# Fifteen tiles of a gather moved from GpSimd to single-row fetches by SyncE in a graph layer

## The chip, the cores and the metric

The kernel runs on one core of one Trainium2 chip. Its five engines are TensorE (PE, matrix products into PSUM), VectorE (DVE), ScalarE (ACT), GpSimd (POOL) and SyncE (SP). Each has an instruction stream of its own, and they meet through semaphores. Transfers are carried by 16 DMA engines; SyncE, ScalarE and GpSimd can issue them, and all gathers by an index are issued by GpSimd. The metric is the time of one execution on the device, in microseconds; a median of several runs is compared.

## The reference

A graph layer over 12500 nodes of 64 features and 200000 edges, sorted by target, with 64 relations. The relations' weights come from 64 bases:

```
W = einsum('rb,bio->rio', comp, basis)
msg = node_feats[src] * norm
s = segment_sum(msg, etype * N + dst)        # per relation and target
h = relu(einsum('rni,rio->no', s, W) + bias)
res = relu(node_feats @ res_w.T + res_b)
y = h + res                                   # then batch norm over the nodes
out = layernorm(x + batchnorm(y))             # layer norm over the features
```

## The kernel before

The edges stand in 1563 tiles of 128. Two ways lead from an edge's source row to its target's sum.

The *table way*, for 1043 tiles: a table in HBM holds x[node] @ W[relation] for every node and relation. For each tile GpSimd gathers 128 rows of it with one indirect DMA (L436) into one of 16 slots; four tiles are a group. TensorE multiplies a tile's rows by a selection matrix that VectorE made (L871), which adds the edges of equal target, and sums the four tiles of a group in PSUM (L500, `sum_group`). VectorE adds the window to h (L886). A slot comes free when its group has been summed, so group n waits for group n - 4 (L429).

The *direct way*, for the first 520 tiles: the rows of x themselves are gathered, and W is applied after the sum. TensorE multiplies a tile's rows by a matrix that selects by target and relation (L523, `sum_pair`), ScalarE copies the result out of PSUM (L690), and `transform` (L537) applies the relations' weights.

The program has three stages. In the first, to about 650 us, TensorE computes the table, 98 node tiles of four units, ScalarE and VectorE copy the units out of PSUM, and SyncE stores them to HBM (L322). Beside that GpSimd gathers the 520 direct tiles in batches of five (L394), and SyncE stores each batch to HBM as `x_direct` (L327), because the SBUF that holds a batch is a ring of six. SyncE's order is fixed: the four stores of tile t, then the store of batch t + 3, up to tile 97 and batch 100; batches 101 to 103 follow at the end. GpSimd runs through its 520 gathers, then waits until every store of the table has landed (L402 to L403), reads two mode flags (`modes`, L296 and L297, one register each) and begins on the table.

In the second stage a loop of 65 turns runs on each engine. One turn sums four groups of the table way (16 tiles) and four pairs of the direct way (8 tiles), applies `transform` to the pairs of the turn before and computes a chunk of the residual product. For each pair SyncE loads two tiles from `x_direct` (L351) into `direct_x`, one buffer for each q; it waits until the pair of the turn before has been summed. VectorE reads the windows' places into registers (L878): four from `base_row` and eight from `direct_base_row` a turn.

The third stage, from about 1984 us, is batch norm and layer norm.

The lines around the change are these, of SyncE and of TensorE:

```
wait(sp, pairs_summed, QUADS * (i - 1) + q + 1)
sp.dma_start(direct_x[:, q, :],
             x_direct[:, bass.ds((i * DIRECT_PER_TURN + q * PAIR) * F, PAIR * F)]
             ).then_inc(direct_loaded[q], 16)
```

Of the kernel before, what the change touches and what calls it, by code (L numbers as in the profile page):

```python
# [33 lines left out]
P = 128  # L34
N_NODES = 12500
N_EDGES = 200000
F = 64
# [5 lines left out]
NODE_TILES = -(-N_NODES // P)  # L43
# [6 lines left out]
GROUP = 4  # L50
# [3 lines left out]
QUADS = 4  # L54
# [7 lines left out]
DIRECT_TILES = TURNS * DIRECT_PER_TURN  # L62
FIRST_GROUP = DIRECT_TILES // GROUP
BATCH = 5
BATCHES = DIRECT_TILES // BATCH
RING = 6
RING_AT = 2 * ROW
ROWS_AT = RING_AT + RING * BATCH * F
# [6 lines left out]
ZERO_COLUMNS = 2048  # L75
RES_CHUNKS = TURNS - 1
RES_NODES = NODES_PADDED // RES_CHUNKS
assert DIRECT_TILES % (GROUP * BATCH) == 0 and BATCHES >= NODE_TILES and RES_NODES * RES_CHUNKS == NODES_PADDED
assert 0 <= GROUPS - FIRST_GROUP - TURNS * QUADS < QUADS

WINDOW = 128
# [24 lines left out]
def gnn_program(nc, x_rows, x2T, src_cols, type_cols, dst_cols, dst_flat, weight_cols, basis2, compT,  # L106
# [5 lines left out]
    with ctx:  # L112
        def sb(name, shape, dt):
            return ctx.enter_context(nc.sbuf_tensor(name, shape, dt))

        def sem(name):
            return ctx.enter_context(nc.semaphore(name))
# [43 lines left out]
        wide_select = w_high[:, :].bitcast(f32).rearrange("p (k n) -> p k n", k=GROUP)  # L161
        wide_iota = w_mid[:, 0:2 * WIDE].bitcast(f32)

        w_pairs = sb("w_pairs", [P, REL_PAIRS, F], f32)

        x_hm = sb("x_hm", [P, 2, P], bf16)
# [54 lines left out]
        direct_gathered = [sem(f"direct_gathered_{s}") for s in range(RING)]  # L221
        direct_stored = [sem(f"direct_stored_{s}") for s in range(RING)]
        direct_loaded = [sem(f"direct_loaded_{q}") for q in range(QUADS)]
        pair_selected = sem("pair_selected")
        pairs_summed = sem("pairs_summed")
        pairs_evacuated = sem("pairs_evacuated")
# [61 lines left out]
        def wait(engine, semaphore, value):  # L288

            if not isinstance(value, int) or value > 0:  # L290
                engine.wait_ge(semaphore, value)
# [12 lines left out]
        @block.sync  # L304
        def _(sp):
            sp.dma_start(direct_src[:, 0:FIRST_COLUMNS], src_cols[:, 0:FIRST_COLUMNS]).then_inc(s_direct_first, 16)
            sp.dma_start(basis_sb, basis2).then_inc(s_basis, 16)
            sp.dma_start(xT[:, 0:2 * P], x2T[:, 0:2 * P]).then_inc(s_x, 16)
            sp.dma_start(type_i, type_cols).then_inc(s_edges, 16)
            sp.dma_start(dst_i, dst_cols).then_inc(s_edges, 16)  # L310
            sp.dma_start(row_index[:, :], src_cols).then_inc(s_edges, 16)
            sp.dma_start(xT[:, 2 * P:NODES_PADDED], x2T[:, 2 * P:NODES_PADDED]).then_inc(s_x_rest, 16)
            sp.dma_start(dst_rows, dst_flat[0:GP * GJ * GE].rearrange("(p n) -> p n", p=GP)).then_inc(s_rows, 16)
            sp.dma_start(dst_last, dst_flat[GP * GJ * GE:N_EDGES].unsqueeze(0)).then_inc(s_rows, 16)
            sp.dma_start(dst_direct, dst_flat[0:DIRECT_TILES * P].rearrange("(p n) -> p n", p=TURNS)).then_inc(s_rows, 16)
# [13 lines left out]

            for b in range(AHEAD):  # L330
                store_direct(b, b, 0)
            with sp.Fori(0, NODE_TILES // RING) as lap:
                for s in range(RING):
                    store_tile(RING // 2 * lap + s // 2, s % 2)
                    store_direct(RING * lap + s + AHEAD, (s + AHEAD) % RING, lap + (s + AHEAD) // RING)
            for t in range(NODE_TILES // RING * RING, NODE_TILES):
                store_tile(t // 2, t % 2)
                store_direct(t + AHEAD, (t + AHEAD) % RING, (t + AHEAD) // RING)
            for b in range(NODE_TILES + AHEAD, BATCHES):
                store_direct(b, b % RING, b // RING)  # L340

            table_stored(sp)
            for s in range(RING):
                sp.wait_ge(direct_stored[s], 16 * len(range(s, BATCHES, RING)))
            group_span, direct_span = modes(sp)
            with sp.If((group_span < WINDOW) & (direct_span < NARROW)):
                def load_direct(i):
                    for q in range(QUADS):

                        wait(sp, pairs_summed, QUADS * (i - 1) + q + 1)  # L350
                        sp.dma_start(direct_x[:, q, :],  # L351
                                     x_direct[:, bass.ds((i * DIRECT_PER_TURN + q * PAIR) * F, PAIR * F)]
                                     ).then_inc(direct_loaded[q], 16)

                load_direct(0)
                with sp.Fori(1, TURNS) as i:
                    load_direct(i)

            for b, (n0, m, k) in enumerate(BLOCKS):
                sp.wait_ge(z_ready_even if b % 2 == 0 else z_ready_odd, b // 2 + 1)  # L360
                sp.dma_start(out[n0:n0 + m * k, :].rearrange("(p k) f -> p (k f)", k=k),
                             z_buf[0:m, b % ZS, 0:k * F]).then_inc(z_stored[b % ZS], 16)
            for s in range(ZS):
                sp.wait_ge(z_stored[s], 16 * len(range(s, len(BLOCKS), ZS)))
# [100 lines left out]
        def _(pe):  # L465
# [47 lines left out]

            def sum_pair(n, i, q):

                pe.wait_ge(pair_selected, n + 1)
                pe.wait_ge(direct_loaded[q], 16 * (i + 1))
                wait(pe, pairs_evacuated, n - 1)
                bank = (QUADS + q % 2) * BANK
                half = KEYS // 2  # L520
                for j in range(PAIR):
                    for parity in range(2):
                        last = nc.tensor.matmul(  # L523
                            psum[parity * F:(parity + 1) * F, bank + j * half:bank + (j + 1) * half],
                            direct_x[:, q, j * F:(j + 1) * F],
                            pair_select[:, q % 2, j, parity * half:(parity + 1) * half],
                            start=True, stop=True)
                last.then_inc(pairs_summed, 1)
# [23 lines left out]
            with pe.If((group_span < WINDOW) & (direct_span < NARROW)):  # L552
                def both(i):
                    for q in range(QUADS):
                        n = QUADS * i + q
                        sum_group(q, i, narrow(q), WINDOW, n + 1, n + 1)
                        if q < 2 and not (isinstance(i, int) and i == 0):
                            transform(i - 1, q)
                        sum_pair(n, i, q)

                both(0)
                with pe.Fori(1, TURNS) as i:
                    both(i)
                    res_chunk(i)
                for n in range(TURNS * QUADS, GROUPS - FIRST_GROUP):
                    sum_group(n % QUADS, n // QUADS, narrow(n % QUADS), WINDOW, n + 1, n + 1, **tail(FIRST_GROUP + n))
                transform(TURNS - 1, 0)
                transform(TURNS - 1, 1)
# [40 lines left out]
        def _(act):  # L609
# [72 lines left out]
            with act.If((group_span < WINDOW) & (direct_span < NARROW)):  # L682
                def evacuate_pair(n, i, q):
                    act.wait_ge(pairs_summed, n + 1)
                    if q == 0:

                        wait(act, transformed, i)
                    bank = (QUADS + q % 2) * BANK
                    columns = PAIR * NARROW
                    nc.scalar.copy(  # L690
                        pair_sums[:, :, q * columns:(q + 1) * columns].rearrange("p r (j n) -> p r j n", j=PAIR),
                        psum[:, bank:bank + BANK].rearrange("p (j r n) -> p r j n", j=PAIR, n=NARROW),
                    ).then_inc(pairs_evacuated, 1)

                def pairs(i):

                    for q in range(QUADS):
                        evacuate_pair(QUADS * i + q, i, q)

                pairs(0)  # L700
                with act.Fori(1, TURNS) as i:
                    pairs(i)
                    evacuate_res(i)
            with act.Else():
# [443 lines left out]
```

## Time and profile before

| | |
|---|---|
| median of 3 runs | 2061.82 us (2056.61 to 2063.22) |
| the profiled execution | 2059.87 us, of which the span of its instructions is 2058.0 us |
| GpSimd busy | 1534.8 us (75% of the span), 1597 instructions |
| TensorE busy | 1582.6 us (77%), matmuls pipelined |
| VectorE, ScalarE busy | 1107.8 us (54%), 420.7 us (20%) |
| mean granted TensorE clock | 0.876 of full speed |
| HBM traffic | 81.84 MB read, 225.77 MB written |

A busy share is a mean over three stages with different limits, so the span is read by stage. The chain that ended last says which engine's work was waited for from the last instruction back. In the timelines a row gives the start in us from the span's beginning, the duration, and in brackets how long the engine stood idle before it and what ended that. A name with a q at its end (SPq, POOLq) is the engine's instruction sequencer, which can be ahead of the engine; for SyncE it is all there is.

### The profile page before, as it was taken

To read this page: it belongs to the slowest core of one execution; us is meant where nothing else is said; L and a number is where in the kernel's file an instruction comes from. 1 tells how busy PE (TensorE), PEld (TensorE's weight loads), DVE (VectorE), ACT (ScalarE), POOL (GpSimd) and SP (SyncE) were. 2 spreads that over 40 slices of the span, in tenths; PEclk is the share of its full clock that TensorE was granted. 3 is DMA by queue.
4 is the path that set the end of the run, shared out by engine and by line. 5 is a ranking of instruction groups with operands and counts; after the bars stand their busy time and mean duration, and the time that the engine had idled before them with its cause. 6 is when DMAs were issued, how large, how long until landed. Compare 5 with 4: busy or idle time off the path is not lost.

```text
span 2058.0 us, 39101 instructions
## 1 busy us (share of the span) xinstructions
PE 1582.6 (77%) x11264; PEld 1026.9 (50%) x11264; DVE 1107.8 (54%) x3162; ACT 420.7 (20%) x585; POOL 1534.8 (75%) x1597
## 2 busy tenths in 40 slices
PE   4898999999993777777677767878777778787854
PEld 2333433333331555655565556656555566565644
DVE  5756766656663554454545555444445454544447
ACT  4333333333331111111111111111111111111133
POOL 7777777777777777777777777777777777777763
PEclk8999999999997899899987998787899977878777
DMA  9999999999997122111211212121211111111101
GB/s 338 347 407 395 400 397 398 403 397 399 393 392 266 40 39 40 37 40 39 40 38 40 39 39 40 37 40 37 40 39 39 39 40 37 40 38 39 38 18 63
DMA packets 163355, 308.07 MB, mean 150 GB/s; under 512 B 38533, under 2 KB 85580, under 8 KB 162990
## 3 DMA queue, kind: packets, MB, share of 16 engines
q1 hardware_dynamic: 111969, 255.67, 32.0%
q0 software_dynamic: 50016, 51.30, 12.8%
q10 hardware_dynamic: 1338, 0.79, 0.1%
q14 instruction: 25, 0.20, 0.0%
q8 instruction: 7, 0.11, 0.0%
HBM read 81.84 MB, written 225.77 MB: 149 GB/s over the span
## 4 chain that ended last, share of the span: by engine, by line
POOL 52%; issue 24%; SPq 8%; DMA 6%; PE 5%; DVE 4%; ACT 0%; DVEq 0%; POOLq 0%; ACTq 0%
POOL gathered_rows L436 43%; POOL h_arena L394 10%; SPq L322 6%; DMA message_table<-y_stage 4%; SPq L327 2%; PE psum L603 1%; PE psum L537 1%; PE psum L485 1%; DMA row_index<-src_cols 1%; PE psum L486 1%; PE psum L487 1%; DVE y_stage L1042 1%; DMA gathered_rows<-message_table,row_index 1%; DVE y_stage L818 1%; PE psum L500 0%
## 5 line engine op out<-in xcount | busy, mean ns | idle before, releaser
L436 POOL DMA_INDIRECT gathered_rows<-message_table,row_index x1043 | 1004.4, 963 | 317.8 <-issue 315.4
L500 PE MATMUL psum<-y_stage,gathered_rows 128*64 128x128 f32 x2086 | 423.2, 314 | 355.1 <-DMA gathered_rows<-message_table,row_index 317.8
L394 POOL DMA_INDIRECT h_arena<-x_rows,direct_src x520 | 498.9, 959 | 158.8 <-issue 153.3
L500 PEld LDWEIGHTS psum<-y_stage,gathered_rows 128*64 128x64 f32 x2086 | 250.9, 151 | 541.4 <-DMA gathered_rows<-message_table,row_index 447.3
L690 ACT COPY y_stage<-psum 128x512 f32<-128x512 f32 x260 | 152.4, 586 | 1162.5 <-PE psum L537 609.3
L886 DVE TENSOR_TENSOR h_arena<-h_arena,psum 64x128 f32 x261 | 73.1, 280 | 540.0 <-PE psum L500 537.5
L523 PE MATMUL psum<-y_stage 128*64 128x256 f32 x2080 | 359.6, 437 | 0.0
L485 PE MATMUL psum<-w_lowhigh,x_hl 128*128 128x512 bf16 x784 | 300.4, 383 | 66.3 <-DVE x_hl L800 32.0
L818 DVE COPY y_stage<-psum 128x1024 f32<-128x1024 f32 x196 | 239.5, 1225 | 190.7 <-DMA message_table<-y_stage 122.6
L537 PE MATMUL psum<-y_stage,w_pairs 128*64 128x64 f32 x4160 | 330.8, 252 | 0.0
L537 PEld LDWEIGHTS psum<-y_stage,w_pairs 128*64 128x64 f32 x4160 | 329.2, 167 | 0.3 <-issue 0.3
L486 PE MATMUL psum<-w_mid,x_hm 128*128 128x512 bf16 x784 | 299.8, 382 | 0.0
L487 PE MATMUL psum<-w_high,x_hm 128*128 128x512 bf16 x784 | 299.4, 382 | 0.0
L871 DVE TENSOR_SCALAR y_stage<-node_iota,dst_key,weight 128x128 f32<-128x128 f32 x1044 | 289.9, 346 | 0.5 <-DVE h_arena L854 0.5
L893 DVE TENSOR_SCALAR y_stage<-key_iota,direct_key,weight 128x512 f32<-128x512 f32 x520 | 277.6, 557 | 17.7 <-issue 15.7
L643 ACT COPY y_stage<-psum 128x1024 f32<-128x1024 f32 x196 | 198.2, 1012 | 402.9 <-DMA message_table<-y_stage 333.6
L523 PEld LDWEIGHTS psum<-y_stage 128*64 128x64 f32 x2080 | 212.2, 156 | 11.4
L485 PEld LDWEIGHTS psum<-w_lowhigh,x_hl 128*128 128x128 bf16 x784 | 76.4, 97 | 244.2 <-issue 129.9
L907 DVE TENSOR_TENSOR h_arena<-h_arena,psum 64x8 f32 x520 | 77.3, 149 | 113.2 <-PE psum L537 103.9
L487 PEld LDWEIGHTS psum<-w_high,x_hm 128*128 128x128 bf16 x784 | 77.0, 98 | 94.6 <-issue 3.3
L486 PEld LDWEIGHTS psum<-w_mid,x_hm 128*128 128x128 bf16 x784 | 76.9, 98 | 64.0 <-issue 2.5
L545 PE MATMUL psum<-xT,res_w 128*64 x128 | 47.4, 466 | 0.0
(83 smaller groups left out, 425.9 us busy)
## 6 DMA issues: line engine op xcount, KB each, us to landing
message_table<-y_stage SPq DMA_DIRECT2D x392, 512.0 KB, 7.9
gathered_rows<-message_table,row_index POOLq DMA_INDIRECT x1043, 2.4
x_direct<-h_arena SPq DMA_DIRECT2D x104, 160.0 KB, 7.4
y_stage<-x_direct SPq DMA_DIRECT2D x260, 64.0 KB, 1.9
h_arena<-x_rows,direct_src POOLq DMA_INDIRECT x520
xT<-x2T SPq DMA_DIRECT2D x1, 6144.0 KB, 30.7
out<-y_stage SPq DMA_DIRECT2D x12, 256.0 KB, 2.0
h_arena<-basis SPq DMA_DIRECT2D x1, 2048.0 KB, 8.9
```

The costliest lines, as they stand in the source:

```text
L394: pool.indirect_dma_start(out=direct_rows[:, s, k, :], out_offset=None, in_=x_rows, in_offset=bass.IndirectOffsetOnAxis(ap=direct_src[:, t ...
L436: pool.indirect_dma_start(out=gathered_rows[0:rows, slot, :], out_offset=None, in_=table, in_offset=bass.IndirectOffsetOnAxis(ap=row_index ...
L485: nc.tensor.matmul(psum[:, at], x_hl[:, t, :], w_lowhigh[:, at], start=True, stop=False)
L486: nc.tensor.matmul(psum[:, at], x_hm[:, t, :], w_mid[:, at], start=False, stop=False)
L487: last = nc.tensor.matmul(psum[:, at], x_hm[:, t, :], w_high[:, at], start=False, stop=True)
L500: last = nc.tensor.matmul(psum[0:F, q * BANK:q * BANK + width], gathered_rows[0:rows, slot, :], rhs(k, rows), start=(k == 0), stop=(k == t ...
L523: last = nc.tensor.matmul(psum[parity * F:(parity + 1) * F, bank + j * half:bank + (j + 1) * half], direct_x[:, q, j * F:(j + 1) * F], pai ...
L537: last = nc.tensor.matmul(psum[0:F, 6 * BANK:6 * BANK + DIRECT_PER_TURN * NARROW], w_pairs[:, r, :], pair_sums[:, r, :], start=(r == 0), s ...
L643: nc.scalar.copy(stage(t, u), unit_psum(u)).then_inc(act_free, 1)
L818: nc.vector.tensor_copy(stage(t, u), unit_psum(u)).then_inc(dve_free, 1)
L871: last = nc.vector.tensor_scalar(select[:, s, k, :], node_iota[:, 0:WINDOW], dst_key[:, bass.ds(t, 1)], weight[:, bass.ds(t, 1)], ALU.is_e ...
L893: last = nc.vector.tensor_scalar(pair_select[:, q % 2, j, :], key_iota[:, :], direct_key[:, bass.ds(t, 1)], weight[:, bass.ds(t, 1)], ALU. ...
```

## The change

The last 15 of the 520 direct tiles (tiles 505 to 519) are no longer gathered by GpSimd and no longer pass through `x_direct`. GpSimd has 505 direct gathers, SyncE 101 batches to store; the interleaved order of the table's stores is the same.

SyncE, once it has read the modes, loads the pairs of turn 0, then fetches the 1920 source numbers of those tiles in one DMA into one partition (`late_src`, in the place of weights that are no longer needed), and waits for it. A loop over the 15 tiles then loads 16 numbers at a time into registers and issues one DMA for each, which brings one row of x (256 bytes) from HBM straight into its partition of `late_x`. Eight semaphores, one for each group of 16 partitions, count the arrivals.

All further loads of `x_direct` are issued by ScalarE: after it has copied out the pair q of turn i, it issues the load of pair q of turn i + 1.

TensorE's loop runs to turn 62. It then waits for all rows of all 15 tiles, and turns 63 and 64 are written out; in them a tile from 505 on is read from `late_x`.

```diff
-BATCHES = DIRECT_TILES // BATCH
+LATE_TILES = 15
+LATE_FROM = DIRECT_TILES - LATE_TILES
+LATE_TURN = LATE_FROM // DIRECT_PER_TURN
+LATE_ROWS = 16
+BATCHES = LATE_FROM // BATCH
...
-                def load_direct(i):
-                    for q in range(QUADS):
-
-                        wait(sp, pairs_summed, QUADS * (i - 1) + q + 1)
-                        sp.dma_start(direct_x[:, q, :],
-                                     x_direct[:, bass.ds((i * DIRECT_PER_TURN + q * PAIR) * F, PAIR * F)]
-                                     ).then_inc(direct_loaded[q], 16)
-
-                load_direct(0)
-                with sp.Fori(1, TURNS) as i:
-                    load_direct(i)
+                for q in range(QUADS):
+                    sp.dma_start(direct_x[:, q, :],
+                                 x_direct[:, q * PAIR * F:(q + 1) * PAIR * F]).then_inc(direct_loaded[q], 16)
+                sp.dma_start(late_src.rearrange("o (t p) -> o t p", p=P),
+                             src_cols[:, LATE_FROM:DIRECT_TILES].rearrange("p t -> t p").unsqueeze(0),
+                             allow_slow_non_contiguous=True).then_inc(s_late_src, 16)
+                sp.wait_ge(s_late_src, 16)
+                with sp.Fori(0, LATE_TILES) as t:
+                    for g in range(P // LATE_ROWS):
+                        nodes = nc.values_load_multi_w_load_instructions(
+                            late_src[0:1, bass.ds(t * P + g * LATE_ROWS, LATE_ROWS)],
...
+                        for k in range(LATE_ROWS):
+                            p = g * LATE_ROWS + k
+                            sp.dma_start(late_x[p:p + 1, bass.ds(t * F, F)],
+                                         x_rows[bass.ds(nodes[k], 1), :]).then_inc(late_fetched[g], 16)
...
-                with pe.Fori(1, TURNS) as i:
+                with pe.Fori(1, LATE_TURN) as i:
+                    both(i)
+                    res_chunk(i)
+                for g in range(P // LATE_ROWS):
+                    pe.wait_ge(late_fetched[g], 16 * LATE_ROWS * LATE_TILES)
+                for i in range(LATE_TURN, TURNS):
                     both(i)
                     res_chunk(i)
...
+                def load_direct(i, q):
+                    first = i * DIRECT_PER_TURN + q * PAIR
+                    tiles = min(PAIR, LATE_FROM - first) if isinstance(i, int) else PAIR
+                    act.dma_start(direct_x[:, q, 0:tiles * F],
+                                  x_direct[:, bass.ds(first * F, tiles * F)]).then_inc(direct_loaded[q], 16)
+
                 def pairs(i):
 
                     for q in range(QUADS):
                         evacuate_pair(QUADS * i + q, i, q)
-
+                        if not isinstance(i, int) or (i + 1) * DIRECT_PER_TURN + q * PAIR < LATE_FROM:
+                            load_direct(i + 1, q)
```

Before, SyncE's stream ends its table stores with four batches and then holds the loop of pair loads (L351, `y_stage` is the memory of `direct_x`; ISA is the register arithmetic of an address):

```order
92 L322 DMA message_table<-y_stage 128x1024 x4
93 L327 DMA x_direct<-h_arena 128x320 x4
101 L351 DMA y_stage<-x_direct 128x128 x4
102 L356 UNCONDITIONAL_BRANCH
103 L356 ISA
104 L351 ISA
105 L351 DMA y_stage<-x_direct 128x128
106 L291 REGISTER_ALU
```

Now one batch follows the last table stores, and the loop holds a register load and 16 times an ISA and a row DMA, eight times over (`w_high` is the memory of `late_src`, `w_mid` that of `late_x`; 1x16x4 is one row cut into 16 pieces of 4 elements):

```order
93 L331 DMA message_table<-y_stage 128x1024 x4
94 L336 DMA x_direct<-h_arena 128x320
102 L357 DMA y_stage<-x_direct 128x128 x4
103 L359 DMA w_high<-src_cols 1x1920x1
104 L363 UNCONDITIONAL_BRANCH
105 L363 ISA
106 L365 TENSOR_LOAD w_high
107 L371 ISA
108 L371 DMA w_mid<-x_rows 1x16x4
109 L371 ISA
110 L371 DMA w_mid<-x_rows 1x16x4
```

Three batch stores left SyncE's stream, the pair loads left its loop, and 1920 row DMAs came in. On ScalarE, the loop of the second stage before (L690 copies a pair's sums out of PSUM, L673 is the residual's chunk):

```order
70 L690 COPY y_stage<-psum 128x32x16
71 L684 REGISTER_ALU
72 L690 COPY y_stage<-psum 128x32x16
73 L684 REGISTER_ALU
74 L690 COPY y_stage<-psum 128x32x16
75 L684 REGISTER_ALU
76 L690 COPY y_stage<-psum 128x32x16
77 L673 ISA
78 L673 ACTIVATE xT<-psum,cols 64x196
```

And the same loop now, where L717 is the copy and L725 the load:

```order
77 L717 COPY y_stage<-psum 128x32x16
78 L725 ISA
79 L725 DMA y_stage<-x_direct 128x128
80 L711 REGISTER_ALU
81 L717 COPY y_stage<-psum 128x32x16
82 L725 ISA
83 L725 DMA y_stage<-x_direct 128x128
84 L711 REGISTER_ALU
```

Each copy is followed by a load for the next turn, where the loads stood in SyncE's loop.

## Rows read from the trace of the kernel before

**Rows 1.** The page's chain that ended last, by engine and by line.
```profile
POOL 52%; issue 24%; SPq 8%; DMA 6%; PE 5%; DVE 4%; ACT 0%; DVEq 0%; POOLq 0%; ACTq 0%
POOL gathered_rows L436 43%; POOL h_arena L394 10%; SPq L322 6%; DMA message_table<-y_stage 4%; SPq L327 2%; PE psum L603 1%; PE psum L537 1%; PE psum L485 1%; DMA row_index<-src_cols 1%; PE psum L486 1%; PE psum L487 1%; DVE y_stage L1042 1%; DMA gathered_rows<-message_table,row_index 1%; DVE y_stage L818 1%; PE psum L500 0%
```
**Rows 2.** The page's groups, the gathers: count | busy us, mean ns | idle before, releaser.
```profile
L436 POOL DMA_INDIRECT gathered_rows<-message_table,row_index x1043 | 1004.4, 963 | 317.8 <-issue 315.4
L394 POOL DMA_INDIRECT h_arena<-x_rows,direct_src x520 | 498.9, 959 | 158.8 <-issue 153.3
```
**Rows 3.** GpSimd's timeline at the seam: start us, us, instruction [idle before].
```profile
660.05 0.94 POOL L394 DMA_INDIRECT h_arena<-x_rows,direct_src  x1 [0.30 <-issue]
661.30 0.94 POOL L436 DMA_INDIRECT gathered_rows<-message_table,row_index  x1 [0.30 <-issue]
```
**Rows 4.** Table stores: DMA view of 640 to 656 us in 0.4 us slices; line L322.
```profile
GB/s 420 405 430 410 404 380 316 369 431 430 384 403 370 435 440 379 430 420 405 410 358 257 225 231 83 24 104 10 0 77 5 282 128 82 0 72 10 0 61 21
...
message_table<-y_stage SPq DMA_DIRECT2D x4, 512.0 KB, 6.2
...
L322 SPq DMA_DIRECT2D message_table<-y_stage x392: 332/964/1247, 39.8 to 643.2; - x196
```
**Rows 5.** Lines L403, L296, L430: duration ns min/median/max, first and last start us.
```profile
L403 POOLq EVENT_SEMAPHORE  x3: 43/43/43, 648.3 to 650.9; - x3
...
L296 SPq TENSOR_LOAD <-span_max x1: 463/463/463, 664.7 to 664.7; - x1
...
L430 POOLq EVENT_SEMAPHORE  x9: 17/17/17, 652.7 to 689.0; - x9
```
**Rows 6.** Waits: who waited for whom, us in total, times, longest.
```profile
ACT y_stage L690 <- PE psum L537: 609.3, 64, 10.6
...
POOL gathered_rows L436 <- PE psum L500: 2.4, 8, 0.3
```
**Rows 7.** Timelines: TensorE's first sum of turn 63, GpSimd's 1025th table gather.
```profile
1942.48 1.57 PE L500 MATMUL psum<-y_stage,gathered_rows 128*64 128x128 f32 x6
...
1958.90 0.94 POOL L436 DMA_INDIRECT gathered_rows<-message_table,row_index  x1 [0.30 <-issue]
```
**Rows 8.** SyncE's timeline, turn 0's four pair loads back to back.
```profile
666.36 1.77 SPq L351 DMA_DIRECT2D y_stage<-x_direct  x4
```
**Rows 9.** DMA issues: count, KB each, median us from issue to landing.
```profile
x_direct<-h_arena SPq DMA_DIRECT2D x104, 160.0 KB, 7.4
...
weight<-weight_cols SPq DMA_DIRECT2D x1, 788.0 KB, 37.4
...
direct_src<-src_cols SPq DMA_DIRECT2D x1, 5.0 KB, 1.8
```
**Rows 10.** SyncE's line L351: duration ns min/median/max, first and last start.
```profile
L351 SPq DMA_DIRECT2D y_stage<-x_direct x260: 332/333/442, 666.4 to 1962.8; - x130
L351 SPq FUSED_REGOPS  x256: 46/46/73, 671.8 to 1962.6; - x128
```
**Rows 11.** Chain pieces, 122.9 to 126 us: L327's arithmetic, its DMA, the next instruction.
```profile
123.09 0.08 SPq L327
...
123.27 0.99 SPq L327
...
124.31 0.04 SPq L321
```
**Rows 12.** Stage 662 to 1984 us: busy us (count) by engine, clock, DMA share, GB/s.
```profile
662.00:1984.00 1322.00, 992.76 (x8385) 775.18 (x8386) 654.40 (x2337) 176.65 (x323) 1003.65 (x1043) 0.84 0.19 39
```
**Rows 13.** Lines L878, L297: duration ns min/median/max, first and last start.
```profile
L878 DVEq TENSOR_LOAD <-base_row x66: 315/966/979, 667.3 to 1985.6; - x66
L878 DVEq TENSOR_LOAD <-direct_base_row x65: 600/603/616, 690.2 to 1986.4; - x65
...
L297 SPq TENSOR_LOAD <-span_max x1: 280/280/280, 665.5 to 665.5; - x1
L297 DVEq TENSOR_LOAD <-span_max x1: 322/322/322, 665.8 to 665.8; - x1
```

More of the change, by code:

```diff
@@ L77 @@
 RES_NODES = NODES_PADDED // RES_CHUNKS
-assert DIRECT_TILES % (GROUP * BATCH) == 0 and BATCHES >= NODE_TILES and RES_NODES * RES_CHUNKS == NODES_PADDED
+assert DIRECT_TILES % GROUP == 0 and LATE_FROM % BATCH == 0 and BATCHES >= NODE_TILES and RES_NODES * RES_CHUNKS == NODES_PADDED
 assert 0 <= GROUPS - FIRST_GROUP - TURNS * QUADS < QUADS
@@ L162, in gnn_program @@
         wide_iota = w_mid[:, 0:2 * WIDE].bitcast(f32)
+        late_src = w_high[0:1, :].bitcast(i32)[:, 0:LATE_TILES * P]
+        late_x = w_mid[:, :].bitcast(f32)[:, 0:LATE_TILES * F]
         w_pairs = sb("w_pairs", [P, REL_PAIRS, F], f32)
@@ L223, in gnn_program @@
         direct_loaded = [sem(f"direct_loaded_{q}") for q in range(QUADS)]
+        s_late_src = sem("s_late_src")
+        late_fetched = [sem(f"late_fetched_{g}") for g in range(P // LATE_ROWS)]
         pair_selected = sem("pair_selected")
@@ L346, in _ @@
             with sp.If((group_span < WINDOW) & (direct_span < NARROW)):
-                def load_direct(i):
-                    for q in range(QUADS):
-                        wait(sp, pairs_summed, QUADS * (i - 1) + q + 1)
-                        sp.dma_start(direct_x[:, q, :],
-                                     x_direct[:, bass.ds((i * DIRECT_PER_TURN + q * PAIR) * F, PAIR * F)]
-                                     ).then_inc(direct_loaded[q], 16)
-                load_direct(0)
-                with sp.Fori(1, TURNS) as i:
-                    load_direct(i)
+                for q in range(QUADS):
[9 more added lines that the diff above has]
+                            late_src[0:1, bass.ds(t * P + g * LATE_ROWS, LATE_ROWS)],
+                            engines=[mybir.EngineType.SP], min_val=0, max_val=N_NODES - 1,
+                            skip_runtime_bounds_check_because="sources are node numbers")[1]
+                        for k in range(LATE_ROWS):
+                            p = g * LATE_ROWS + k
+                            sp.dma_start(late_x[p:p + 1, bass.ds(t * F, F)],
+                                         x_rows[bass.ds(nodes[k], 1), :]).then_inc(late_fetched[g], 16)
             for b, (n0, m, k) in enumerate(BLOCKS):
@@ L514, in sum_pair, with rows @@
             def sum_pair(n, i, q):
+                def rows(j):
+                    if isinstance(i, int) and i * DIRECT_PER_TURN + q * PAIR + j >= LATE_FROM:
+                        t = i * DIRECT_PER_TURN + q * PAIR + j - LATE_FROM
+                        return late_x[:, t * F:(t + 1) * F]
+                    return direct_x[:, q, j * F:(j + 1) * F]
                 pe.wait_ge(pair_selected, n + 1)
-                pe.wait_ge(direct_loaded[q], 16 * (i + 1))
+                if not isinstance(i, int) or i * DIRECT_PER_TURN + q * PAIR < LATE_FROM:
+                    pe.wait_ge(direct_loaded[q], 16 * (i + 1))
                 wait(pe, pairs_evacuated, n - 1)
@@ L524, in sum_pair @@
                             psum[parity * F:(parity + 1) * F, bank + j * half:bank + (j + 1) * half],
-                            direct_x[:, q, j * F:(j + 1) * F],
+                            rows(j),
                             pair_select[:, q % 2, j, parity * half:(parity + 1) * half],
@@ L698, in pairs @@
                         evacuate_pair(QUADS * i + q, i, q)
+                        if not isinstance(i, int) or (i + 1) * DIRECT_PER_TURN + q * PAIR < LATE_FROM:
+                            load_direct(i + 1, q)
+                for s in range(RING):
+                    act.wait_ge(direct_stored[s], 16 * len(range(s, BATCHES, RING)))
                 pairs(0)
-                with act.Fori(1, TURNS) as i:
+                with act.Fori(1, LATE_TURN - 1) as i:
+                    pairs(i)
+                    evacuate_res(i)
+                for i in range(LATE_TURN - 1, TURNS):
                     pairs(i)
```

## The prediction, made before the changed kernel had run

> **What bounds the kernel now.** I read the chain that ended last first, then the groups by line, then the timelines of GpSimd, SyncE and TensorE around the two seams of the program. The chain is GpSimd's: over half the span lies on its two gather lines, and much of "issue" is the pause ahead of each gather [rows 1]. One gather keeps it 0.95 us and the pause is 0.30 us, so it starts one every 1.25 us: 520 direct gathers, then 1043 gathers from the message table [rows 2]. The seam shows no break: the last direct gather starts at 660.05, the first table gather at 661.30 [rows 3]. Yet the table was ready earlier. Its last stores are issued at 643.2, land some 6 to 7 us later, and the traffic falls off after 648.4 [rows 4]. GpSimd's sequencer, which runs ahead of its engine, passes the last wait for those stores at 650.9, reads the two mode flags and is ready to issue the first table gather at 652.7 [rows 5]. So GpSimd starts on the table some 8 us after it could; that is what the change can win there. In the table stage TensorE holds GpSimd up for 2.4 us in all [rows 6], so that stage is as long as its gathers.
>
> **The change part by part.** *Direct gathers.* 505 remain. Fifteen times 1.25 us is 18.75 us, so GpSimd ends them at 661.30 - 18.75 = 642.5. What is late next is the table: the wait ends at 650.9 as before, since SyncE's stores of tiles 96 and 97 stand behind gathers that have not moved and the DMA engines run at 400 GB/s until then [rows 4]. The first table gather then comes at 652.7 + 0.30 = 653.0 instead of 661.30: 8.3 us won of the 18.75. GpSimd's last gathers beside those stores fall away, which could bring the table in up to 1 us sooner; I leave that in the range. VectorE clears its last piece of h once the last direct batch is stored. That store now stands right behind tile 97's four, and its like land in 7.4 us [rows 8]; TensorE starts a few us behind the first gather, and GpSimd has 16 slots, 20 us, before it needs a sum.
>
> *Rows fetched singly.* SyncE now issues 15 x 128 = 1920 row DMAs and 120 register loads beside the table stage. They cost nothing if they end before TensorE reaches turn 63, which waits for all of them. TensorE begins that turn at 1942.5 [rows 7], moved to 1934. A little lateness is hidden too: GpSimd stalls only at its 1025th gather, which reuses the slots of the turn's first group. It is at 1958.9 [rows 7], moved to 1950.6, and wants a sum of over 1 us, so rows that arrive by 1949 cost about nothing. Beyond that it is one for one.
>
> The stream starts when SyncE has read the modes, which took 1.7 us from its wait (first flag 664.7, first load 666.36 [rows 5, 8]), so at about 652.7. Four loads take 1.77 us [rows 8]. The 1920 node numbers come in one DMA of 4-byte pieces that no row shows: between 1.8 us (the smallest list) and 37.4 us (a list that stood behind others) [rows 9]. It is alone and small, so I take 5. First row: 659.5.
>
> One row is a register instruction, a move and a DMA. A dynamic DMA of SyncE is issued in 0.333 us in this stage [rows 10]. Around it, where the addresses take as many register steps, pieces of the chain from 123.09 to 124.31 us are 1.22 us with a DMA of 0.99, so 0.23 us of arithmetic, move and pauses [rows 11]. That gives 0.56 us a row. The lower end is 0.52, with the short arithmetic of L351 (46 ns instead of 80) [rows 10]; the upper, near one, is 0.44 + 0.23 = 0.67, if each waits as the loads issued back to back do [rows 8]; a far one, 1.25 us, is SyncE's store under full DMA load [rows 4], but the DMA share here is 0.19 [rows 12]. I take 0.56, because the issues are 0.56 us apart and not back to back: 1920 x 0.56 = 1075 us.
>
> A register load of 16 is not in the trace. One register takes 280 ns on SyncE and 322 on VectorE, four take 966, eight 603 [rows 13]. The ends are one load of one register, 0.28 us, and 16 at the price of the four, 16 x 242 = 3.87 us. I take the row of eight, which is nearest, and add its eight further registers at (603 - 322)/7 = 40 ns: 0.92 us, and 0.12 for its address. 120 x 1.04 = 125 us (48 to 479).
>
> The Trainium skill, Runtime: NRT & Kernel Launch, section Instruction fetch mechanics, says that a register load costs about 200 ns for each register, also in bulk. By that rule a load of 16 would be an estimated 3.2 us and the 120 loads 399 us. The trace agrees for four registers, 966 ns, and not for eight, 603 [rows 13].
>
> ScalarE's loads share SyncE's way to the DMA engines: 4 in each of turns 1 to 62 and one for turn 63, 249, each at most 0.11 us in SyncE's way (0.44 against 0.333 [rows 8, 10]), 27 us. The 15 returns of SyncE's long loop cost 0 to 1.8 us each, if code must be brought in for as long as the smallest landing [rows 9]; 1 us each, 15, taken.
>
> The Trainium skill, Perfetto Trace Analysis, section DMA Instruction — HWDGE (DVE, Sync), says that the descriptor generator is locked for one issuing sequencer at a time and that this wait lies inside the reported time. The loads back to back, 0.44 us against 0.333, agree [rows 8, 10].
>
> Sum: 659.5 + 1075 + 125 + 27 + 15 = 1901.5. That is 32 us ahead of 1934 and 47 ahead of 1949: hidden, with a margin of 4% of the stream.
>
> *ScalarE's loads.* A load of some 0.52 us follows each evacuation. ScalarE is busy 177 of 1322 us there [rows 12], and its evacuations wait 609 us for one line of TensorE alone [rows 6]. The loads are wanted a turn, 20 us, later. Nothing is queued behind them but the next evacuation and a chunk of the residual. No cost; if that cover were gone, 0.52 us a pair.
>
> *TensorE's last two turns are written out.* Same matmuls in the same order; no cost while GpSimd paces. *The gathers beside the stream.* 1920 x 16 small pieces join 16 DMA engines at a share of 0.19. In the table-writing stage at full share a direct gather kept GpSimd as long (959 against 963 ns [rows 2]), so I expect none; 8 ns a gather would eat the whole gain.
>
> Against the profiled execution (2059.87 us, 1.9 more than its span): 2059.9 - 8.3 = 2051.6. That execution was 1.95 us under the median, 2061.82, so the median becomes 2053.5.
>
> **The rivals.** *A, the stream is late (slower).* SyncE cannot issue a row every 0.56 us. It decides from 0.585 us a row, (1949 - 659.5 - 167)/1920, and the gain is lost at 0.589. For it: the margin is 4%, and issues back to back take 0.44. Against it: SyncE's 260 loads in this stage took 0.333 us in the median with a least of 0.332 [rows 10], so few of them waited, and a row has 16 pieces where those have 128. At 0.67 a row the stream ends at 2112; TensorE, and 20 us of slots later GpSimd, stand still 163 us: 2053.5 + 163 = 2217. Just over the point it is anything from 2054 up.
>
> *B, the register load costs by the register (slower).* With 3.87 us a load the stream grows by 354 to 2256, 307 past 1949: 2360. For it the four registers, against it the eight. By the rule of the Trainium skill's page Runtime: NRT & Kernel Launch, section Instruction fetch mechanics, 200 ns a register, it would be an estimated 2280.
>
> *C, the gain is given back.* If the stream's traffic makes each of GpSimd's table gathers 8 ns longer, 1043 x 8 ns = 8.3 us are lost: 2062. For it: the mean is 963 ns where 0.94 is the usual [rows 2, 3], so some are longer for a cause that no row shows. Against it: 959 in the stage with five times the DMA share.
>
> *D, the table comes in sooner,* and the full 18.75 us count: 2043. Against it: the sequencer's wait ended at 650.9, and nothing ahead of tile 97's stores is taken away. The change would then do what fifteen gathers promise; with the table as next bound it does less than half of that.
>
> **How the numbers follow.** Forecast 0.62, A 0.13, B 0.06, C 0.13, D 0.06. The likeliest gives 2053.5 with a range of its own of 2046 to 2059: the 8.3 us, up to 1 us of an earlier table, 3 us for the spread of the runs (2056.6 to 2063.2) and some us of unequal gathers. To hold 8 in 10 I reach down to D and up over C into the weaker half of A: 2041 to 2095. What a measurement can tell from no change is 0.3%, 6.2 us; the forecast is only 2 us above that, so it counts as faster 7 times in 10 and as the same otherwise. Faster: 0.62 x 0.72 + D = 0.51. Same: 0.17 + most of C = 0.27. Slower: A, B and a little of C = 0.22.
>
> **What would show it.** Right: L394's successor has 505 gathers and ends near 642; the first table gather starts at 652 to 653.5 with GpSimd idle some 10 us ahead of it; row DMAs of 0.33 us, starts 0.56 us apart, register loads about 0.9 us, last row before 1934; TensorE has no wait of many us at turn 63; ScalarE's evacuations start where they did. Wrong: a long wait of TensorE near 1934 with GpSimd idle behind it (A, or B if the register loads are 3 to 4 us); gathers longer than 0.95 us (C); the sequencer past the table's wait before 649 (D).

## The result and the profile after

The changed kernel takes 2382.85 us (median of 4 runs, 2382.64 to 2383.9), the kernel before 2060.98 us (median of 4, 2056.61 to 2063.22): a ratio of 1.1574, with a 95% interval from 1.1554 to 1.1594. The prediction was 2053.5 us, so its sign was wrong. What happened is its rival A, far past the point from which it decides.

The page of the changed kernel, chain that ended last, by engine and by line, answers to [rows 1]:

```profile
SPq 62%; issue 17%; POOL 9%; DMA 4%; PE 4%; DVE 3%; ACT 0%; ACTq 0%; DVEq 0%; POOLq 0%
SPq L371 50%; POOL h_arena L409 8%; SPq L365 5%; SPq L331 5%; DMA message_table<-y_stage 2%; SPq L336 1%; PE psum L630 1%; PE psum L500 1%; PE psum L501 1%; PE psum L502 1%; POOL gathered_rows L451 1%; DMA row_index<-src_cols 1%; DVE y_stage L1082 1%; DMA w_high<-src_cols 1%; DMA x_direct<-h_arena 0%
```

GpSimd's table gathers fell from 43% of the chain to 1%. The end is now set by SyncE's queue: L371 is the row DMA, L365 the register load.

GpSimd's timeline at the seam (start us, duration us, [idle before]) answers to [rows 3], and its first gather behind the wait for rows stands below:

```profile
641.90 0.95 POOL L409 DMA_INDIRECT h_arena<-x_rows,direct_src  x1 [0.30 <-issue]
653.58 0.94 POOL L451 DMA_INDIRECT gathered_rows<-message_table,row_index  x1 [10.73 <-issue]
...
2282.47 0.98 POOL L451 DMA_INDIRECT gathered_rows<-message_table,row_index  x1 [334.17 <-PE psum L515]
```

The seam is as forecast: the direct gathers end at 642.8, the first table gather starts at 653.58 instead of 661.30, 7.7 us won. These are lost again in one place, where GpSimd stands still for 334 us.

The waits (who waited for whom: us in total, times, longest), and TensorE's timeline at turn 63, the same instruction as in [rows 7], show why:

```profile
PE psum L515 <- DMA w_mid<-x_rows: 347.5, 1, 347.5
POOL gathered_rows L451 <- PE psum L515: 335.4, 5, 334.2
```
```profile
2279.72 1.94 PE L515 MATMUL psum<-y_stage,gathered_rows 128*64 128x128 f32 x8 [347.46 <-DMA w_mid<-x_rows]
```

TensorE reached turn 63 at 1932.3 (2279.72 less 347.46; 1934 had been forecast) and waited once, for the rows. 334 lost and 7.7 won make 326 us; the two profiled spans differ by 2381.1 - 2058.0 = 323.

SyncE's lines for the row DMA with its arithmetic and for the register load (duration ns min/median/max, first and last start us) answer to [rows 10, 13]:

```profile
L371 SPq FUSED_REGOPS  x1920: 64/64/107, 668.7 to 2277.4; - x192
L371 SPq MOVE w_mid<-x_rows x1920: 29/29/39, 668.9 to 2277.5; - x192
L371 SPq DMA_DIRECT2D w_mid<-x_rows x1920: 528/529/1105, 668.9 to 2277.5; - x192
L365 SPq TENSOR_LOAD <-w_high x120: 967/975/1190, 667.5 to 2265.2; - x120
```

The issue of one row takes 529 ns where 333 had been assumed. With 64 + 29 ns of arithmetic and move and some 120 ns of pauses, rows start 0.74 us apart instead of 0.56; the prediction's own deciding point was 0.585.

The busy time by engine in three stretches (us and count, granted clock, DMA share, GB/s) answers to [rows 12]:

```profile
653.60:1930.00 1276.40, 932.39 (x8116) 719.94 (x8118) 631.03 (x2264) 172.42 (x312) 968.90 (x1010) 0.88 0.21 40
1930.00:2278.00 348.00, 2.26 (x12) 1.23 (x7) 2.31 (x7) 1.00 (x2) 14.03 (x15) 0.50 0.03 2
2278.00:2306.00 28.00, 24.64 (x254) 21.78 (x256) 16.77 (x62) 4.41 (x8) 17.80 (x19) 0.87 0.10 21
```

Up to 1930 the gathers keep their pace (960 ns in the mean, 963 before), and only the seam has moved; TensorE's granted clock is 0.88 where a like stretch of before had 0.84 [rows 12]. Then for 348 us the engines do next to nothing (GpSimd gathers on for 14 us until its slots are full) and the DMA engines are busy 3%. The last row is issued at 2277.5 and TensorE goes on at 2279.72: the transfers are not slow, they are issued slowly. TensorE's granted clock is 0.50 there, the lower level of 1.2 GHz, while it waits.

### The profile page after: what moved, and what is told of

It is laid out like the page before. It is cut to its first block, busy times and chain, and to the rows that moved or that the text cites. A ratio compares the mean times of both kernels' runs of the same rounds, so it can differ in the third digit from the quotient of the medians.

```text
span 2381.1 us, 44667 instructions
## 1 busy us (share of the span) xinstructions
PE 1549.6 (65%) x11264; PEld 996.4 (42%) x11264; DVE 1106.1 (46%) x3162; ACT 422.2 (18%) x585; POOL 1518.1 (64%) x1582
## 4 chain that ended last, share of the span: by engine, by line
SPq 62%; issue 17%; POOL 9%; DMA 4%; PE 4%; DVE 3%; ACT 0%; ACTq 0%; DVEq 0%; POOLq 0%
SPq L371 50%; POOL h_arena L409 8%; SPq L365 5%; SPq L331 5%; DMA message_table<-y_stage 2%; SPq L336 1%; PE psum L630 1%; PE psum L500 1%; PE psum L501 1%; PE psum L502 1%; POOL gathered_rows L451 1%; DMA row_index<-src_cols 1%; DVE y_stage L1082 1%; DMA w_high<-src_cols 1%; DMA x_direct<-h_arena 0%
## 5 line engine op out<-in xcount | busy, mean ns | idle before, releaser
L515 PE MATMUL psum<-y_stage,gathered_rows 128*64 128x128 f32 x2086 | 417.6, 307 | 710.1 <-DMA gathered_rows<-message_table,row_index 356.8
L515 PEld LDWEIGHTS psum<-y_stage,gathered_rows 128*64 128x64 f32 x2086 | 243.4, 147 | 899.1 <-DMA gathered_rows<-message_table,row_index 470.9
L409 POOL DMA_INDIRECT h_arena<-x_rows,direct_src x505 | 485.3, 961 | 154.2 <-issue 149.4
L717 ACT COPY y_stage<-psum 128x512 f32<-128x512 f32 x260 | 152.2, 585 | 1483.1 <-PE psum L559 899.7
L545 PE MATMUL psum<-y_stage 128*64 128x256 f32 x2020 | 334.4, 424 | 0.0
L559 PE MATMUL psum<-y_stage,w_pairs 128*64 128x64 f32 x4160 | 315.8, 245 | 0.0
L559 PEld LDWEIGHTS psum<-y_stage,w_pairs 128*64 128x64 f32 x4160 | 314.1, 161 | 0.2 <-issue 0.2
L545 PEld LDWEIGHTS psum<-y_stage 128*64 128x64 f32 x2020 | 196.5, 150 | 8.5
L567 PE MATMUL psum<-xT,res_w 128*64 (+1 forms) x128 | 45.3, 448 | 0.0
```

The costliest lines, as they stand in the source:

```text
L409: pool.indirect_dma_start(out=direct_rows[:, s, k, :], out_offset=None, in_=x_rows, in_offset=bass.IndirectOffsetOnAxis(ap=direct_src[:, t ...
L515: last = nc.tensor.matmul(psum[0:F, q * BANK:q * BANK + width], gathered_rows[0:rows, slot, :], rhs(k, rows), start=(k == 0), stop=(k == t ...
L545: last = nc.tensor.matmul(psum[parity * F:(parity + 1) * F, bank + j * half:bank + (j + 1) * half], rows(j), pair_select[:, q % 2, j, pari ...
L559: last = nc.tensor.matmul(psum[0:F, 6 * BANK:6 * BANK + DIRECT_PER_TURN * NARROW], w_pairs[:, r, :], pair_sums[:, r, :], start=(r == 0), s ...
```

## The experiments

The open question was why a row's DMA takes 529 ns where SyncE's pair loads took 333 [rows 10]. Two things are new in it: both its addresses are in registers, and it brings one row of one partition, cut into 16 pieces of 4 numbers. T1 blames the registers, T2 the cut, T3 the two together.

**e1, ten tiles instead of fifteen.** It asks whether the length of the stream is the whole loss.

```diff
-LATE_TILES = 15
+LATE_TILES = 10
```

> Ten late tiles instead of fifteen, 1280 rows. Theory (the whole loss is the length of SyncE's stream): one turn of its loop took 107.3 us with fifteen tiles ((2277.5 - 667.5)/15), so the stream ends at 667.5 + 1073 = 1741, some 190 us before TensorE's turn 63, and the long wait there is gone. GpSimd has 510 direct gathers, ends them near 648 and still waits for the table, so its first table gather stays at 653.6: 7.7 us won of 661.30, and 2053 us (2051 to 2055). Rival 1 (the traffic of the rows or ScalarE's loads cost something beside the stream): GpSimd's table gathers are longer or its waits for TensorE more than 5 us, and the time is 2058 or more. Rival 2 (the table comes in sooner with fewer gathers beside it): the first table gather moves with the number of gathers, by 6 us between fifteen and ten tiles.

Measured: 2051.32 us, 0.9935 of the kernel before (0.9921 to 0.9948). GpSimd's seam, and the group of its table gathers (busy us, mean ns | idle before):

```profile
648.67 0.95 POOL L409 DMA_INDIRECT h_arena<-x_rows,direct_src  x1 [0.30 <-DMA message_table<-y_stage]
653.94 0.95 POOL L451 DMA_INDIRECT gathered_rows<-message_table,row_index  x1 [4.32 <-issue]
...
L451 POOL DMA_INDIRECT gathered_rows<-message_table,row_index x1043 | 1003.7, 962 | 322.0 <-issue 320.5 <-PE psum L515 1.5
```

The last row is issued at 1739.2 and nobody waits for it. With ten tiles the first table gather comes at 653.94, with fifteen at 653.58: the table binds there, and rival 2 falls. GpSimd waits 1.5 us for TensorE, so rival 1 falls too. The gain was real, and in the changed kernel the stream's length took it.

**e2, the fifteen tiles written out.** The place in SBUF becomes a constant.

```diff
-                with sp.Fori(0, LATE_TILES) as t:
+                for t in range(LATE_TILES):
...
-                            sp.dma_start(late_x[p:p + 1, bass.ds(t * F, F)],
+                            sp.dma_start(late_x[p:p + 1, t * F:(t + 1) * F],
```

> Fifteen tiles, the loop over the tiles written out, so that the place in SBUF is a constant and only the source row is in a register. Theory T1 (a DMA with register addresses on both sides takes 0.529 us to issue, with one such side 0.333): rows start 0.333 + 0.15 us apart or somewhat more (0.48 to 0.56), the stream takes 1920 x 0.52 + 120 x 1.1 = 1130 us and ends near 1800, hidden, and the time is 2053. Theory T2 (a single row cut into 16 pieces takes 0.529 wherever its addresses are): rows 0.68 to 0.74 us apart, only the pauses of the loop's returns fall away, about 50 us, and the time is 2240 to 2340. In both, the gaps of 2.4 us at a loop's return are gone, unless the straight code has to wait for its own fetching: then gaps stand at regular places in it.

Measured: 2052.69 us, ratio 0.9934 (0.992 to 0.9948), 330 us less than the changed kernel. Its row DMA:

```profile
L371 SPq DMA_DIRECT2D w_mid<-x_rows x1920: 224/225/334, 669.2 to 1623.1; - x192
```

The total is T1's, but the 225 ns are below what T1 allowed. The built program shows that two things changed at once: with a constant place the row is no longer cut (1x64 where it was 1x16x4). So e2 shows a remedy and does not tell T1 from T2.

**e3, six forms of a row's DMA in one kernel.** Those of the loop differ as in these lines:

```diff
+                            if g < 2:
+                                sp.dma_start(late_x[p:p + 1, bass.ds(t * F, F)],
+                                             x_rows[bass.ds(nodes[k], 1), :]).then_inc(late_fetched[g], 16)
+                            elif g < 4:
+                                sp.dma_start(late_x[p:p + 1, bass.ds(t * F, F)],
+                                             x_rows[p:p + 1, :]).then_inc(late_fetched[g], 16)
+                            elif g == 4:
+                                sp.dma_start(late_x[p:p + 1, bass.ds(t * F, F - 3)],
+                                             x_rows[bass.ds(nodes[k], 1), 0:F - 3]).then_inc(late_fetched[g], 16)
...
```

> Ten late tiles, in which SyncE issues six forms of a row's DMA beside each other, so that their issue times can be compared in one trace. It leaves out some of the true rows (a constant row in their place) and some features of others. Forms: source register with constant place, and both constant (first tile, written out); both registers, and constant source with register place (loop); both registers with 61, 62 and 60 features, which are cut into 1, 2 and 15 pieces; and a load of 128 partitions x 64 from x_direct with registers on both sides. T1 (registers on both sides): one register 0.33, none 0.33 (0.43 where it stands right behind another DMA), both 0.53 whatever the pieces, and the 128-partition load with both registers 0.53 too. T2 (small pieces of one partition): 0.53 for every whole row whatever its registers, 0.50 with 15 pieces, down to 0.25 to 0.33 with one piece, and 0.33 for the 128-partition load. If neither holds: both prices add.

Measured in one execution, of 2048.53 us, by line (duration ns min/median/max): source in a register with a constant place (uncut), both constant (uncut), both in registers, constant source, then 61, 62 and 60 features (1, 2 and 15 pieces), and 128 partitions with both in registers:

```profile
L374 SPq DMA_DIRECT2D w_mid<-x_rows x64: 237/237/352, 667.0 to 698.3; - x64
L377 SPq DMA_DIRECT2D w_mid<-x_rows x64: 243/243/257, 698.6 to 716.7; - x64
L385 SPq DMA_DIRECT2D w_mid<-x_rows x288: 528/529/677, 718.6 to 1591.8; - x144
L388 SPq DMA_DIRECT2D w_mid<-x_rows x288: 525/526/546, 744.0 to 1612.9; - x144
L391 SPq DMA_DIRECT2D w_mid<-x_rows x144: 228/229/324, 766.4 to 1621.8; - x144
L394 SPq DMA_DIRECT2D w_mid<-x_rows x144: 584/604/765, 775.1 to 1636.0; - x144
L397 SPq DMA_DIRECT2D w_mid<-x_rows x144: 795/816/912, 789.8 to 1654.4; - x144
L402 SPq DMA_DIRECT2D w_mid<-x_direct x9: 429/434/435, 820.1 to 1668.8; - x9
```

The number of register addresses makes hardly a difference: 237 and 243 uncut with one and none, 229 uncut with two; 526 and 529 cut with one and two. T1 falls. A register in the place goes together with the cut: the whole row is uncut with a constant place (L374) and cut in 16 with a register there (L385, L388). The cut goes with the price, though not in proportion: 2 pieces cost 604, 15 cost 816, 16 cost 529.

**e5, the shape alone.** Nine series of 16 DMAs, all with a constant place and a source in a register; the pieces are kept apart by one element.

```diff
+                def place(k, pieces):
+                    width = F // pieces + 1
+                    return spare[k:k + 1, 0:pieces * width].rearrange("o (a b) -> o a b", b=width)[:, :, 0:width - 1]
```

> Ten late tiles as in e1, and behind the loop nine series of 16 DMAs, all with a constant place in SBUF and a source in a register, so that only the shape differs: one row of 64 numbers in 1, 2, 4, 8, 16 and 32 pieces (the pieces stand one element apart in SBUF, so they stay separate), 16 partitions and 128 partitions of 64 numbers, and 128 partitions of two pieces of 32. Nothing that the kernel computes is left out; the series write to unused memory. In e3 a row in one piece took 0.229 us with registers on both sides, in 2 pieces 0.604, in 15 pieces 0.816, in 16 pieces 0.529, and 128 partitions 0.429. T2 (the cut is what costs, not the register): here too 0.23 for one piece, 0.60 for 2, 0.53 for 16, something between 0.5 and 0.8 for 4, 8 and 32; 16 and 128 partitions 0.33 to 0.43. T3 (the cut costs only together with a place in a register): 0.23 to 0.35 for every row, whatever its pieces. If 16 partitions of 64 numbers, which are 16 pieces too, take 0.33 as well, then it is not the number of pieces but that they lie inside one partition. If two pieces in each of 128 partitions take 0.53 or more, then a third dimension is dear everywhere.

Measured in one execution, of 2046.5 us (1, 2, 4, 8, 16, 32 pieces of one row; 16 partitions; 128 partitions; 128 partitions of two pieces):

```profile
L392 SPq DMA_DIRECT2D w_mid<-x_rows x16: 232/233/346, 1740.6 to 1747.4; - x16
L397 SPq DMA_DIRECT2D w_mid<-x_rows x16: 595/595/715, 1748.5 to 1759.1; - x16
L402 SPq DMA_DIRECT2D w_mid<-x_rows x16: 617/617/643, 1760.8 to 1771.5; - x16
L407 SPq DMA_DIRECT2D w_mid<-x_rows x16: 657/657/667, 1773.3 to 1784.6; - x16
L412 SPq DMA_DIRECT2D w_mid<-x_rows x16: 527/538/570, 1786.6 to 1796.6; - x16
L417 SPq DMA_DIRECT2D w_mid<-x_rows x16: 527/540/558, 1798.5 to 1808.0; - x16
L422 SPq DMA_DIRECT2D w_mid<-x_direct x16: 327/328/356, 1810.2 to 1817.6; - x16
L427 SPq DMA_DIRECT2D w_mid<-x_direct x16: 346/381/484, 1819.2 to 1826.7; - x16
L432 SPq DMA_DIRECT2D w_mid<-x_direct x16: 411/418/427, 1828.8 to 1836.5; - x16
```

T3 falls: a cut row costs 527 to 657 with a constant place as well. The pieces of e5 stand apart in SBUF, those of the changed kernel side by side; in 16 pieces both take about 0.53 us. Nor is it the number of pieces: 16 pieces that are 16 partitions take 328. Two pieces in each of 128 partitions take 418, so an inner cut as such is not dear either. Dear is a single partition cut in itself.

**e8 and e9, each half of e2's double edit by itself, in the whole kernel.** e8 keeps the loop and both registers and fetches 61 numbers, which go uncut; e9 is e2 with the row cut.

```diff
-                            sp.dma_start(late_x[p:p + 1, bass.ds(t * F, F)],
-                                         x_rows[bass.ds(nodes[k], 1), :]).then_inc(late_fetched[g], 16)
+                            sp.dma_start(late_x[p:p + 1, bass.ds(t * F, F - 3)],
+                                         x_rows[bass.ds(nodes[k], 1), 0:F - 3]).then_inc(late_fetched[g], 16)
```

> Fifteen tiles in the loop as in the changed kernel, with registers on both sides, but a row is fetched without its last three features: 61 numbers have no divisor, so the row goes as one piece. It leaves out those three features of the 15 tiles. T2 (the cut into pieces inside one partition is the whole cause): a DMA takes 0.229 us, rows start 0.44 us apart, the stream is 1920 x 0.44 + 120 x 1.1 + 52 of pauses = 1029 us and ends near 1700; hidden, 2048 to 2056 us. T1 or T3 (the place in a register is needed for, or adds to, the price): 0.33 us or more, and the stream ends after 1880.

```diff
-                            sp.dma_start(late_x[p:p + 1, t * F:(t + 1) * F],
-                                         x_rows[bass.ds(nodes[k], 1), :]).then_inc(late_fetched[g], 16)
+                            sp.dma_start(late_x[p:p + 1, t, :, 0:4],
+                                         x_rows[bass.ds(nodes[k], 1), :].rearrange("o (a b) -> o a b", b=4)).then_inc(late_fetched[g], 16)
```

> The fifteen tiles written out with constant places as in e2, but each row cut into 16 pieces of 4 numbers, which stand one element apart in SBUF. TensorE reads 64 numbers of these places with the gaps, so that the sums of the 15 tiles are not the true ones. T2 (the cut is the whole cause): a DMA takes 0.53 us although its place is constant, rows start 0.71 us apart, the stream is 1920 x 0.71 + 120 x 1.33 + 20 = 1543 us and ends near 2211; TensorE waits for it, and the time is 2211 + 106 = 2317 (2290 to 2345). T1 or T3 (a constant place is cheap, cut or not): the stream ends before 1850 and the time is 2048 to 2056.

Measured: e8 2050.22 us, ratio 0.993 (0.9903 to 0.9957); e9 2235.33 us, ratio 1.0824 (1.0795 to 1.0853). The row DMA of e8, then that of e9, and e9's wait:

```profile
L371 SPq DMA_DIRECT2D w_mid<-x_rows x1920: 233/234/349, 668.2 to 1728.3; - x192
```
```profile
L371 SPq DMA_DIRECT2D w_mid<-x_rows x1920: 506/506/1845, 668.4 to 2130.8; - x192
...
PE psum L515 <- DMA w_mid<-x_rows: 199.2, 1, 199.2
```

T2 has both. The loss comes and goes with the cut alone. e9's size was missed by 82 us: its rows start 0.69 us apart and not 0.71, its register loads take 973 ns and not the 1231 of e2, some 70 us of the 82 together.

**e4, e6 and e7, ScalarE's loads alone.** e4 and e7 are one kernel: all 520 direct tiles through GpSimd, no row fetched singly, the loads on ScalarE. e6 is the kernel before, run against itself.

```diff
-LATE_TILES = 15
+LATE_TILES = 0
...
-                with sp.Fori(0, LATE_TILES) as t:
...
```

> Only the other part of the change: all 520 direct tiles go through GpSimd and x_direct as before, no row is fetched singly, and ScalarE issues the loads of x_direct behind its evacuations. Theory (these loads are hidden, as in the prediction): the first table gather near 661.3, TensorE and GpSimd as before, 2061 us within 3 us. Rival: an issue of 0.34 us and its arithmetic behind each evacuation delay ScalarE's next one on the path, 256 x 0.5 us: up to 2190 us.

> The kernel before once more, as a kernel of its own beside its own runs: it shows what a ratio of this kind is worth, and gives a trace of it on this chip. Theory (the 0.2% by which e4 was ahead is real): the ratio here is 1.000 within 0.001. Rival (it is the spread of the runs): the ratio here is off by 0.002 as well.

> e4 once more, on the same chip as e6: ScalarE issues the loads of x_direct, all else is as before. If the 0.2% of e4 is real, 2 to 6 us ahead of the kernel before again; if it is the spread, within 2 us of it.

Measured: e4 2060.08 us, ratio 0.998 (0.997 to 0.999); e7 2055.93, ratio 0.9979 (0.9968 to 0.9989); e6 2060.44, ratio 1.0006 (0.9994 to 1.0017). So the loads are hidden, as predicted, and worth 0.2% besides, some 4 us, which repeats and which the kernel before against itself does not show. Where it comes from stays open; it is not the seam, as the first table gather starts at 663.22 in e4, 661.22 in e7 and 661.90 in e6. The page's group of table gathers (busy us, mean ns | idle) is, in e4, e7 and e6:

```profile
L435 POOL DMA_INDIRECT gathered_rows<-message_table,row_index x1043 | 1003.5, 962 | 318.0 <-issue 316.8
```
```profile
L435 POOL DMA_INDIRECT gathered_rows<-message_table,row_index x1043 | 1000.4, 959 | 317.9 <-issue 317.6
```
```profile
L436 POOL DMA_INDIRECT gathered_rows<-message_table,row_index x1043 | 1005.3, 964 | 317.9 <-issue 316.6
```

The idle time is the same, the gathers differ by up to 5 us in all; with 1004.4 in the first profile of before [rows 2], e4's trace shows hardly anything of the 4 us. One profile of each cannot settle 4 us.

Those 4 us and e1's seam, 661.30 - 653.94 = 7.4 us, make 11 us of the 10.7 to 16.3 that e1 gains; that the two simply add was not tried. e1, e2 and e8 all come out at 2050 to 2053 us, and e1 and e2 are versions that beat both kernels.

## Why the prediction was wrong, step by step

**The step that failed** is the term 1920 x 0.56 = 1075 us, by its DMA: 0.333 us, taken from the pair loads of 128 partitions [rows 10] for a DMA of one partition in 16 pieces. Its argument, that issues which are not back to back take 0.333, was about another thing than the one that decides: in e5, with a move between them, a row in one piece takes 233 ns, 16 partitions 328 and a row in 16 pieces 538. What it set against rival A, that a row has 16 pieces where the pair loads have 128, counted the wrong thing: with 16 pieces in both, the one partition takes 0.21 us more than the 16 partitions. No DMA of before has a partition cut in itself. It has single loads into one uncut partition, in the busy first stage, and they give no price: 232 ns (L666, ScalarE, 520 numbers), 541 (L664, ScalarE, 391) and 447 (L314, SyncE, 320). The measured term is 1920 x 0.74 = 1421 us, 346 of the 376 us by which the last row (2277.5) missed the forecast (1901.5); the later start (8 us) and the returns (37 us) add to that, and the collisions that did not come take 27 off. The near upper bound, 0.67, did not hold either. The bound at 1.25 did, and the sum of the bounds could have told more: between 0.52 and 1.25 the deciding point of 0.585 lies near the lower end. The chance of 0.13 for rival A came from a margin of 4% on a price that no row showed.

**Start of the stream.** 659.5 forecast, first register load at 667.5. The 1920 node numbers landed 12.2 us after their issue, not 5; inside the bounds of 1.8 and 37.4. The loads before them started at 653.25, not 652.7.

**Register load.** 0.92 + 0.12 us forecast, 0.975 measured [rows 13]: right, and rival B with it out. The Trainium skill, Runtime: NRT & Kernel Launch, section Instruction fetch mechanics, gives about 200 ns for a register; 16 registers in 0.975 us are 61 ns each, so the measurement decides against that figure here.

**ScalarE's collisions.** 27 us forecast, about nothing measured. The price of 0.11 us came from four loads that SyncE alone issued back to back [rows 8]; such loads show nothing of what two sequencers cost each other, nor anything of the lock that the prediction cites beside them. In the changed kernel 258 of the 1920 row DMAs overlap a load of ScalarE, and their mean is 530.6 ns, like that of the others. 64 rows took over 540 ns, 2.5 us more in all, and only 11 of these overlap such a load.

**Returns of the loop.** 1 us each forecast. The returning branch of the first tile starts at 773.3 and the next instruction at 775.8:

```profile
L363 SPq COMPARE_BRANCH  x1: 58/58/58, 773.3 to 773.3; - x1
L363 SPq FUSED_REGOPS  x1: 59/59/59, 775.8 to 775.8; - x1
```

Over the 14 returns into the loop the gap is 2.4 to 2.8 us. With three pauses of 0.35 us in each turn that is some 52 us over the stream instead of 15. The straight code of e2 has the short pauses, and none of 2.4 us. The same section of the Trainium skill's page Runtime: NRT & Kernel Launch says that a branch taken to a page that is not at hand has to fetch it before execution goes on, and that straight code is fetched ahead; the trace agrees, with a gap of 2.5 us at the first return of a loop of one tile's 128 rows, in which the profile's queue of instructions moves one packet of 8 KB. That the fetch is the whole of the gap is not shown.

**What was right.** The 7.7 us (8.3 forecast), the table as the next bound behind 15 or 10 gathers (D out), TensorE at turn 63 at 1932.3 (1934), and no giving back by longer gathers (C out: 960 ns in the mean with the rows beside them, 963 before). Rival A's formula, one for one beyond 1949, holds: 2277.5 - 1949 = 328 us late, 334 us of standing still. By it the time is 2053.5 + 328 = 2381.5 us; 2382.85 was measured. The 7.4 us that the prediction reads for a batch store from [rows 8] stand in [rows 9].

## What to carry to other kernels

An issue has a price by its shape: take it from a DMA of the same partitions and pieces, and look in the built program at how a row is cut, since here a row was cut where a register stood in the address of its place. Here, in a stage with a DMA share of some 0.2, a row of one partition cost 0.23 us in one piece and 0.51 to 0.82 us in two or more. Where a long stream must end before a deadline, the likeliest price of its step is not enough: if the deciding price lies near the lower bound, the change is a bet, and fewer steps take the bet away (here ten tiles, which won as much as fifteen with uncut rows).

## What the runs showed of the hardware beyond that

- A single partition in pieces: 595 ns in 2, 617 in 4, 657 in 8, 816 in 15, but 538 in 16 and 540 in 32 (e3, e5). Why 16 is cheaper than 2 was not tried.
- A register load of 16 takes longer where the rows ahead of it are issued faster: 973 to 975 ns behind rows of 506 and 529 ns, 1137 behind 234, 1231 behind 225 (e9, the changed kernel, e8, e2). It is not explained.
- A load of 1920 pieces of 4 bytes held SyncE 1.085 us and landed after 12.2 us, while the DMA engines were busy 85% of the time at 40 GB/s (655 to 667.4).
